# Seven gathered tiles of each pass over the edges are fetched row by row from SyncE's queue instead of by GpSimd's indirect DMA

## The diff under test

SIDE_ROWS = 5, so SIDE_STEPS = 26 and SIDE_BATCHES = 28, 54, 80, 106, 132, 158 and 184. In each of these batches the fourth tile is no longer gathered by GpSimd. SyncE reads the tile's 128 row numbers, five in a step, from a small tile in SBUF into registers, and issues one DMA for each row into a side buffer, over the 26 steps from 28 to 3 steps ahead of the batch. At the batch's own step it waits for the rows, waits until the gather buffer is free, and copies the side buffer to the tile's place in the gather buffer. GpSimd, at this tile, waits for the copy and adds 16 to the buffer's semaphore in place of the gather. SyncE's programs of the four passes are unrolled (`steps` for `pipeline`). In the first pass GpSimd's lead goes from 11 to 15 tiles.

```diff
--- before.py
+++ after.py
@@ -27,6 +27,9 @@
 NP = NT * P
 NB = -(-NT // BT)
 NSLOTS = 3
+SIDE_ROWS = 5
+SIDE_STEPS = -(-P // SIDE_ROWS)
+SIDE_BATCHES = range(SIDE_STEPS + 2, BATCHES, SIDE_STEPS)
 COMBS = 7
 FAR = -3.0e38
 EPS = 1e-5
@@ -159,6 +162,7 @@
         g["src"] = sb("src", [P, TILES + SLOTS * BT], I32)
         g["x"] = sb("x", [P, NT, D])
         g["xT"] = sb("xT", [P, NT * P])
+        g["side_src"] = sb("side_src", [len(SIDE_BATCHES), P], I32)
         g["last"] = sb("last", [P, NT], I32)
         g["first"] = sb("first", [P, NT], I32)
         g["has"] = sb("has", [P, NT])
@@ -224,7 +228,7 @@
         self.half_i = [ph.sb(f"half_i{j}", [P, TILES], I32) for j in range(2)]
         self.halves = [ph.sb(f"half{j}", [P, TILES], BF16) for j in range(2)]
         (self.s_src, self.s_dst, self.s_w, self.s_x, self.s_same, self.s_id, self.s_mask, self.s_tp, self.s_tc, self.s_link,
-         self.s_rim, self.s_open) = (ph.sem(n) for n in ("src", "dst", "w", "x", "same", "id", "mask", "tp", "tc", "slink", "rim", "open"))
+         self.s_rim, self.s_open, self.s_side_src) = (ph.sem(n) for n in ("src", "dst", "w", "x", "same", "id", "mask", "tp", "tc", "slink", "rim", "open", "sidesrc"))
         w, wide = g["w"], g["wide"]
         max_in, gate_in, att_in = g["follow"]
         line = lambda a: a.rearrange("(a n) -> a n", a=1)
@@ -256,6 +260,8 @@
     def sync_first(self, sp):
         d, chunk = self.d, lambda a: a.rearrange("(p i) -> p i", p=P)
         sp.dma_start(self.g["src"][:, :], d["src"]).then_inc(self.s_src, 16)
+        by_side = d["src_row"].rearrange("(a b p) -> a b p", b=SIDE_STEPS * BT, p=P)
+        sp.dma_start(self.g["side_src"][:, :], by_side[1:1 + len(SIDE_BATCHES), 3 * BT - 1, :]).then_inc(self.s_side_src, 16)
         for j in range(3):
             sp.dma_start(self.dst[j][:, :], chunk(d["dst"][j:j + EP])).then_inc(self.s_dst, 16)
         sp.dma_start(self.src[:, :], chunk(d["src_row"])).then_inc(self.s_dst, 16)
@@ -490,10 +496,10 @@
 
 def edge_buffers(ph, width, depth=DEEP):
     gath = [ph.sb(f"gath{k}", [P, BT, width]) for k in range(depth)]
-    return gath, ph.slot_sems("gath", depth), ph.sem("go")
-
-
-def gatherer(gp, g, table, gath, s_gath, s_go, s_free, s_pace, behind, s_copied=None):
+    return gath, ph.slot_sems("gath", depth), ph.sem("put"), ph.sem("go")
+
+
+def gatherer(gp, g, table, gath, s_gath, s_put, s_go, s_free, s_pace, behind, s_copied=None):
 
 
 
@@ -508,10 +514,48 @@
             tile = n * BT + t
             if n >= PACED and (tile - behind) % BT == 0:
                 gp.wait_ge(s_pace, (tile - behind) // BT + 1)
+            if t == BT - 1 and n in SIDE_BATCHES:
+                gp.wait_ge(s_put, 16 * (SIDE_BATCHES.index(n) + 1))
+                gp.inc_swdge_sem([s_gath[k]], [16])
+                continue
             gp.indirect_dma_start(out=gath[k][:, t, :], out_offset=None, in_=table,
                                   in_offset=bass.IndirectOffsetOnAxis(ap=g["src"][:, tile:tile + 1], axis=0)).then_inc(s_gath[k], 16)
 
 
+class SideRows:
+
+
+
+
+    def __init__(self, nc, ph, g, table, gath, s_put, s_free, s_copied=None):
+        self.nc, self.src, self.table, self.gath, self.s_put, self.s_free, self.s_copied = nc, g["side_src"], table, gath, s_put, s_free, s_copied
+        self.rows = [ph.sb(f"side{k}", [P, gath[0].shape[2]]) for k in range(2)]
+        self.s_rows = ph.slot_sems("side", SLOTS)
+
+    def fetch(self, sp, n):
+        j, i = divmod(n, SIDE_STEPS)
+        if j >= len(SIDE_BATCHES):
+            return
+        if i == 0 and j >= 2:
+            sp.wait_ge(self.s_free, SIDE_BATCHES[j - 2] + 1)
+        first, end = i * SIDE_ROWS, min((i + 1) * SIDE_ROWS, P)
+        _, row = self.nc.values_load_multi_w_load_instructions(
+            self.src[j:j + 1, first:end], engines=[mybir.EngineType.SP], min_val=0, max_val=N - 1,
+            skip_runtime_bounds_check_because="src holds numbers of nodes, as the reference's own indexing needs")
+        for p in range(first, end):
+            sp.dma_start(self.rows[j % 2][p:p + 1, :], self.table[bass.ds(row[p - first], 1), :]).then_inc(self.s_rows[j % SLOTS], 16)
+
+    def put(self, sp, n):
+        if n not in SIDE_BATCHES:
+            return
+        j, k, r = SIDE_BATCHES.index(n), n % len(self.gath), n // len(self.gath)
+        sp.wait_ge(self.s_rows[j % SLOTS], 16 * P * (j // SLOTS + 1))
+        room(sp, self.s_free, n, len(self.gath))
+        if self.s_copied:
+            stored(sp, self.s_copied, k, r)
+        sp.dma_start(self.gath[k][:, BT - 1, :], self.rows[j % 2][:, :]).then_inc(self.s_put, 16)
+
+
 def short(k, r):
 
     return k % SLOTS, r * (DEEP // SLOTS) + k // SLOTS
@@ -530,7 +574,7 @@
 def edges_sum(nc, d, g):
 
     with Phase(nc, "L0") as ph:
-        gath, s_gath, s_go = edge_buffers(ph, D)
+        gath, s_gath, s_put, s_go = edge_buffers(ph, D)
         mask = [ph.sb(f"mask{k}", [P, BE], BF16) for k in range(SLOTS)]
         acc = [ph.sb(f"acc{k}", [P, BE]) for k in range(SLOTS)]
         back = [ph.sb(f"back{k}", [P, BT, D]) for k in range(SLOTS)]
@@ -552,8 +596,9 @@
             setup.sync_first(sp)
             beside.sync_before(sp)
             setup.sync_rows(sp)
-            load, fill = mask_load(sp, g["same"], mask, s_mask, s_scan), beside.sync_stage(sp)
-            pipeline(sp, BATCHES, SLOTS, [(0, load), (0, fill)])
+            load, fill, side = mask_load(sp, g["same"], mask, s_mask, s_scan), beside.sync_stage(sp), SideRows(nc, ph, g, d["x"], gath, s_put, s_turn)
+            sp.wait_ge(setup.s_side_src, 16)
+            steps(BATCHES, SLOTS, [(0, load), (0, fill), (0, lambda n, k, r: side.put(sp, n)), (0, lambda n, k, r: side.fetch(sp, n))])
             beside.all_filled(sp)
             setup.sync_last(sp)
 
@@ -562,7 +607,7 @@
             setup.pool_first(gp)
             beside.pool_before(gp)
             gp.wait_ge(setup.s_src, 16)
-            gatherer(gp, g, d["x"], gath, s_gath, s_go, s_turn, s_turn, 11)
+            gatherer(gp, g, d["x"], gath, s_gath, s_put, s_go, s_turn, s_turn, 15)
 
         @block.tensor
         def _(pe):
@@ -803,12 +848,13 @@
             def load_seed(n, k, r):
                 room(sp, s_turns, n, SLOTS)
                 sp.dma_start(seed[k][:, :].rearrange("p (t f) -> p t f", t=BT), seeds[:, bass.ds(n * BT, BT), :]).then_inc(s_seed[k], 16)
-            pipeline(sp, BATCHES, SLOTS, [(0, load_seed), (0, mask_load(sp, g["same"], same, s_same, s_dest)),
-                                          (2, mask_load(sp, g["fresh"], fresh, s_fresh, s_max))])
+            side = SideRows(nc, ph, g, g["tab"], gath, s_put, s_sent)
+            steps(BATCHES, SLOTS, [(0, load_seed), (0, mask_load(sp, g["same"], same, s_same, s_dest)),
+                                   (2, mask_load(sp, g["fresh"], fresh, s_fresh, s_max)), (0, lambda n, k, r: side.put(sp, n)), (0, lambda n, k, r: side.fetch(sp, n))])
 
         @block.gpsimd
         def _(gp):
-            gatherer(gp, g, g["tab"], gath, s_gath, s_go, s_sent, s_turns, 7)
+            gatherer(gp, g, g["tab"], gath, s_gath, s_put, s_go, s_sent, s_turns, 7)
 
         @block.tensor
         def _(pe):
@@ -893,7 +939,7 @@
     H = slice(0, HID)
     ONE = 3 * HIGH
     with Phase(nc, "L2a") as ph:
-        gath, s_gath, s_go = edge_buffers(ph, W2)
+        gath, s_gath, s_put, s_go = edge_buffers(ph, W2)
         slot = lambda name, width=BE, dtype=F32, p=HID: [ph.sb(f"{name}{k}", [p, width], dtype) for k in range(SLOTS)]
         same, seed = slot("same", BE, BF16), slot("seed", BT * HID, F32, P)
         dest, pre, hid = (slot(n) for n in ("dest", "pre", "hid"))
@@ -931,15 +977,16 @@
 
             def keep_low(n, k, r):
                 if k == 0:
-                    sp.dma_start(g["kept_low"][:, bass.ds(r, 1), :], g["low"][bass.ds(n * BE, BE)].unsqueeze(0).unsqueeze(0).to_broadcast([P, 1, BE])).then_inc(s_kept, 16)
-            pipeline(sp, BATCHES, SLOTS, [(0, load_seed), (0, load_same), (2, keep_low)])
+                    sp.dma_start(g["kept_low"][:, r:r + 1, :], g["low"][n * BE:(n + 1) * BE].unsqueeze(0).unsqueeze(0).to_broadcast([P, 1, BE])).then_inc(s_kept, 16)
+            side = SideRows(nc, ph, g, g["tab_h"], gath, s_put, s_turn, s_aside)
+            steps(BATCHES, SLOTS, [(0, load_seed), (0, load_same), (2, keep_low), (0, lambda n, k, r: side.put(sp, n)), (0, lambda n, k, r: side.fetch(sp, n))])
             sp.wait_ge(s_kept, 16 * BATCHES // SLOTS)
 
         @block.gpsimd
         def _(gp):
             gp.iota(row_i[:, :], [[1, P]], base=0, channel_multiplier=0).then_inc(s_iota, 1)
             gp.iota(lane_i[:, :], [[1, 1]], base=0, channel_multiplier=1).then_inc(s_iota, 1)
-            gatherer(gp, g, g["tab_h"], gath, s_gath, s_go, s_turn, s_turns, 8, s_aside)
+            gatherer(gp, g, g["tab_h"], gath, s_gath, s_put, s_go, s_turn, s_turns, 8, s_aside)
 
         @block.tensor
         def _(pe):
@@ -1089,7 +1136,7 @@
 
     rings = DEEP // SLOTS
```

(8 more changed lines are left out.)

## What the kernel has to compute

```python
# x: (6250, 128); src, dst: (106250,), sorted by dst
x = layernorm(x + L0(x))   # mean of x[src] over dst, concat with x, @ weight
x = layernorm(x + L1(x))   # relu([x[src], x[dst], w] @ W1 + b1) @ W2 + b2, max over dst, then an update MLP
x = layernorm(x + L2(x))   # gate = sigmoid(gelu([x[src], x[dst]] @ w1 + b1) @ w2 + b2); normalised sum of (x @ conv_w)[src]
x = layernorm(x + L3(x))   # attention: softmax over dst of q[dst].k[src] (4 heads), sum of v[src]; gated skip
```

## Baseline

| | |
|---|---|
| time, median of 3 runs | 6224.94 us (6222.15 to 6236.49) |
| the profiled execution | 6212.02 us, span 6210.3 us |
| GpSimd (POOL) busy | 3951.5 us, 64% of the span |
| TensorE (PE) busy | 3545.6 us, 57% |
| VectorE (DVE) busy | 3493.8 us, 56% |
| ScalarE (ACT) busy | 1575.2 us, 25% |
| mean granted TensorE clock | 0.65 of full |
| DMA engines' share, 1500 to 2700 us | 0.58 |

### One profiled run, no edit

The page is one execution under the profiler, slowest core; times in us unless marked ns, Lnnn a source line. Parts: engine busy times, 40 slices in busy tenths (PEclk is TensorE's granted clock), DMA queues, the critical chain, the costliest instruction groups (busy, mean ns, idle before and its releaser), DMA issues. The chain is left out here.

```text
span 6210.3 us, 85420 instructions
## 1 busy us (share of the span) xinstructions
PE 3545.6 (57%) x19032; PEld 2716.0 (44%) x19032; DVE 3493.8 (56%) x6921; ACT 1575.2 (25%) x3699; POOL 3951.5 (64%) x4525
## 2 busy tenths in 40 slices
PE   3444333334555655554777777767644677767670
PEld 2333222232333433333655555556633555555550
DVE  4554222223766766653766666689955455555555
ACT  1110001131222222232222222258841122222225
POOL 6666566656566666656566666679975555666653
PEclk7555555566777787775555555569976666676665
DMA  6555444524565555524555555569954555555551
GB/s 176 169 159 160 142 154 158 161 64 124 178 181 179 179 180 179 179 83 123 147 150 151 149 150 152 150 204 324 325 165 145 159 172 169 170 172 172 171 163 52
DMA packets 804106, 1015.41 MB, mean 164 GB/s; under 512 B 230791, under 2 KB 509457, under 8 KB 803988
## 3 DMA queue, kind: packets, MB, share of 16 engines
q1 hardware_dynamic: 454068, 466.36, 24.9%
q0 software_dynamic: 144320, 323.10, 19.6%
q10 hardware_dynamic: 205600, 224.71, 10.3%
HBM read 652.13 MB, written 361.61 MB: 163 GB/s over the span
## 5 line engine op out<-in xcount | busy, mean ns | idle before, releaser
L511 POOL DMA_INDIRECT L_gath<-tab_kv,src x832 | 790.2, 950 | 532.9 <-issue 246.6
L511 POOL DMA_INDIRECT L_gath<-tab,src x832 | 797.2, 958 | 451.0 <-issue 240.0
L511 POOL DMA_INDIRECT L2a_gath<-tab_h,src x832 | 790.1, 950 | 454.3 <-issue 249.5
L511 POOL DMA_INDIRECT L_gath<-in_x,src x832 | 789.2, 949 | 454.2 <-issue 234.0
L646 ACT ACTIVATE L_back<-L_pB 128x512 f32<-128x512 f32 x624 | 366.8, 588 | 1200.4 <-remote 704.1
L629 DVE TENSOR_TENSOR_SCAN L_acc<-L_mask,L_acc,L_pT 128x512 f32<-128x512 bf16 x207 | 264.5, 1278 | 696.8 <-remote 475.7
L617 PE MATMUL L_pB<-ident,L_acc 128*128 128x128 f32 x2496 | 511.3, 343 | 106.5 <-ACT L_back L646 69.1
L617 PEld LDWEIGHTS L_pB<-ident,L_acc 128*128 128x128 f32 x2496 | 399.2, 181 | 293.2 <-issue 272.2
L575 PE MATMUL L_pT<-ident,L_gath 128*128 128x128 f32 x832 | 220.0, 418 | 505.9 <-DMA L_gath<-in_x,src 363.7
L832 PE MATMUL L_pM<-L_hid,w_W 128*128 128x512 f32 x416 | 320.5, 863 | 326.8 <-DVE L_acc L869 174.7
L1228 PE MATMUL L_pR<-L_pv,L_same 128*128 128x132 f32 x1664 | 365.8, 386 | 223.7 <-DVE L_pv L1306 90.8
(11 more groups left out here) (286 smaller groups left out, 7375.3 us busy)
## 6 DMA issues: line engine op xcount, KB each, us to landing
run<-L_back ACTq DMA_DIRECT2D x416, 256.0 KB
L_seed<-seed SPq DMA_DIRECT2D x416, 256.0 KB
run<-L_back ACTq DMA_DIRECT2D x208, 264.0 KB
seed<-L_zeros SPq DMA_DIRECT2D x208, 256.0 KB
sent<-L2a_gath ACTq DMA_DIRECT2D x208, 256.0 KB
L_sent<-sent SPq DMA_DIRECT2D x208, 256.0 KB
run<-L_back SPq DMA_DIRECT2D x208, 256.0 KB
L_mask<-same SPq DMA_DIRECT2D x208, 128.0 KB
```

The lines of the kernel that those rows point to most:

```text
L511: gp.indirect_dma_start(out=gath[k][:, t, :], out_offset=None, in_=table, in_offset=bass.IndirectOffsetOnAxis(ap=g["src"][:, tile:tile + 1 ...
```

## On the chip

Slower: a run takes 12.2% more time than it did.

The changed kernel took 6983.06 us (median of 8 runs, 6973.99 to 7010.08) against 6226.05 us for the kernel before beside it: a ratio of 1.1216, 95% interval 1.1199 to 1.1234, 757 us slower. The profiled execution has a span of 7000.9 us against 6210.3 us.

A forecast was written before the change was run, and what follows sets the result against it. GpSimd was taken as the nearest bound, with the loop through landing and the pace wait close behind. 35 us saved less 8 us gave 27 us net, 6225 - 27 = 6198 us; 8 times in 10 between 6165 and 6262 us.

The forecast's parts named there:

- SyncE's step would fit, narrowly: SyncE's fetching steps: five issues, 3.6 us at the longest, plus two or three own fit a batch of 6.0 us.
- The way to the other side: SyncE's 728 fetching steps: 0.1 us too long each, 73 us, hence 6298 us; slower by over 0.2%: chance 0.27.
- GpSimd and its pace loop would give back 35 us: GpSimd, four gathering passes: 28 tiles fewer at the bare cadence of 1.25 us give 35 us, before 8 us off.
- GpSimd would stand a little at the handoffs: GpSimd at the 28 moved tiles: waits for SyncE's copy; this and the pace wait together cost 8 us.

## Looking back

### Why the prediction was wrong

**The main cause.** SyncE became the engine that sets the pace: in 1340 us of the second pass it waited 4.4 us for others, while TensorE waited 636 us for the seeds that SyncE loads. Its step became too long because many of its instructions run some twenty times slower while GpSimd issues gathers back to back. A step that fetches five rows has 16 instructions more (one register load, and two register instructions and one DMA for each row). With GpSimd's gathers of the second pass taken out and SyncE's program the same, a fetching step took 4.74 us, which would fit into the kernel before's 5.98 us a batch (1243.9 / 208); with the gathers it took 7.39 us. In the first case the longest of 1792 register instructions lasted 42 ns, in the second 420 of 1786 were slow, at 0.7 us or twice that. The two engines hold each other, as at 2206 to 2237 us: gathers back to back slow SyncE, late masks and seeds then stop TensorE, VectorE and GpSimd, SyncE runs fast for a step, and the gathers start again.

**That SyncE's step would fit, narrowly: this step failed.** The prediction took five issues at the longest of the present ones, 0.71 us, for 3.6 us together, and put the register load and the ten register instructions of a step at nothing. It priced DMAs, not instructions: the 0.71 us that it read was no property of a DMA but the slow level, at which a register move of 29 ns costs as much. In the changed kernel's second pass the five DMAs took 2.13 us of a fetching step, less than the 3.6 us; the ten register instructions took 2.68 us and the load 1.24 us, and with 1.33 us for SyncE's own masks, seeds and copies that makes 7.39 us. Without the gathers the register instructions took 0.70 us, the DMAs 1.48 us and the load still 1.17 us. The one-row DMAs do not do it alone: with all 3584 of them sent from fixed addresses, and so without the load and the ten register instructions of a step, the kernel took 1.001 of the time before. What the register loads would cost alone no run shows.

**The way to the other side was named, and mis-sized.** The prediction's strongest adverse case was just this one, a step of SyncE longer than a batch, with masks and seeds late; it put 0.1 us too much on each of 728 fetching steps, 73 us. The measured loss of 757 us, from 6226 to 6983 us, is 757 / 728 = 1.04 us a step. The range ended at 6262 us and did not hold it.

**That GpSimd and its pace loop would give back 35 us: not seen.** GpSimd's busy time fell as counted, by 9 to 12 us a pass, and its idle time rose by 157 to 252 us. With the rows fetched from fixed addresses SyncE had room again, 2.44 us a step ahead of its waits; even there the passes, with seven gathers fewer, were 1 to 44 us longer than those of the kernel before with only SyncE's programs unrolled, which has all the gathers. GpSimd's idle time in the second pass was 483 us there against 466 us, so nothing of some 10 us of saved gathers a pass came through; how much of that is the handoff and how much the one-row DMAs was not taken apart.

**That GpSimd would stand a little at the handoffs: not the cause.** With the rows fetched but the handoffs out and all gathers back on GpSimd, the kernel still took 1.099 of the time before, against 1.122 with the handoffs.

**Unrolling was not priced at all.** The kernel before with SyncE's programs unrolled, and nothing else changed, took 0.990 of the time before (0.9886 to 0.992): constant addresses take a step of SyncE from 10.0 instructions to 3.0. The Trainium skill ("Runtime: NRT & Kernel Launch", "Instruction fetch mechanics") says that a taken branch to a place outside the two pages of instructions then held stops the engine for a fetch, and names this as one reason why kernels prefer full unrolling. The direction agrees with this run, but the run does not tell the branches from the register instructions that fall away, nor whether the loop's branches left the two pages.

What is still open is what SyncE and the gathers share. The traces show when its instructions are slow, not by which path, nor whether it is the issue of the gathers or their transfers. Gathers beside it are not enough: with only SyncE's programs unrolled, three instructions a step with long waits between them, one of 431 DMA issues was slow with three or four gathers started in the 4 us before; in the kernel before 10 of 305 were slow among the first four instructions behind a wait of over 1.5 us, and 208 of 351 among the next four.

### What to carry to other kernels

An engine that only issues DMAs has a budget too: count its instructions for each step, register instructions and loads among them, and price them in the stretch where they will run, beside the neighbours that they will have there and in a row as long as it will be. When one and the same instruction shows two durations in a trace, as 0.33 and 0.71 us here, find out what else runs at each before one of them is taken as its price. Work moved off a busy engine in small pieces with addresses from registers costs several instructions a piece on the engine that takes it; fixed addresses cost one.

### What the runs showed of the hardware

- While GpSimd issued indirect DMAs back to back (every 1.25 us), SyncE's instructions, moves of 29 ns and semaphore increments of 17 ns among them, took about 0.70 us in many cases: in the changed kernel, of those without a wait (DMAs and register loads not counted) with three or four gathers started in the last 4 us 1327 of 3001 were slow, of those with none 5 of 2452. In the pass without gathers of the kernel before, no register move of the mask loads was over 29 ns.
- The slowing needs a row of instructions as well. In the kernel before, with three or four gathers in the last 4 us, 10 of 305 of SyncE's instructions were slow among the first four behind a wait of over 1.5 us, and 208 of 351 among the next four.
- One load of five registers from SBUF took 1.26 us in the median (0.70 to 1.85 us) in the second pass with its gathers taken out, about 0.25 us a register. The Trainium skill ("Runtime: NRT & Kernel Launch", "Instruction fetch mechanics") gives about 200 ns a register; the load here took somewhat more.
- A DMA from a register address cost SyncE 0.41 us from one to the next when undisturbed, with its two register instructions (five in 2.0 us).
- GpSimd's raising of a gather semaphore without a gather took 0.43 to 1.45 us in the seven places of a pass; a gather took 0.95 us.
